# A cross-interaction tower: moving a gather behind GpSimd's low half, and laying x1's rows four partitions apart

## What was changed

In GpSimd's loop no gather stands any more between the accumulation of pair 0 and `low(i, k, 3)`. In the even chunk the third gather goes behind that `low`; the fourth, and the first of the other half, behind `low(i, 0, 5)`. The counting semaphore of the gathers becomes two, one per half. x1's rows for layer two lie four partitions apart (4j and 4j+1), so that ScalarE copies all 128 sums with one instruction; the weights are laid out accordingly, the memset of `feat_b` is gone, and `dense` is loaded at the end.

```diff
--- before.py
+++ after.py
@@ -144,9 +144,9 @@
         w1_here, w2_here, dense_here, top_here = sem("w1_here"), sem("w2_here"), sem("dense_here"), sem("top_here")
         w1_ready, w5h_ready, w5_ready = sem("w1_ready"), sem("w5h_ready"), sem("w5_ready")
         w2h_ready, w2m_ready, w2_ready = sem("w2h_ready"), sem("w2m_ready"), sem("w2_ready")
-        feat_zero, ids_summed = sem("feat_zero"), sem("ids_summed")
+        ids_summed = sem("ids_summed")
         row_ready = sem("row_ready")
-        rows_here = sem("rows_here")
+        rows_here = [sem(f"rows_here{part}") for part in range(2)]
         stored0, stored = sem("stored0"), sem("stored")
         fields_here, apart_here = sem("fields_here"), sem("apart_here")
         rot_here = [[sem(f"rot_here{s}_{j}") for j in range(2)] for s in range(2)]
@@ -182,8 +182,8 @@
 
         def repeated(u, first, count):
 
-            at = 64 * u + first
-            return x1[at:at + count, :].unsqueeze(1).to_broadcast([count, REPS, N])
+            at = 4 * first + u
+            return x1[at:at + 4 * count - 3:4, :].unsqueeze(1).to_broadcast([count, REPS, N])
 
 
         @block.sync
@@ -198,8 +198,6 @@
             sp.dma_start(b2_sb[:], b2).then_inc(w1_here, 16)
             sp.dma_start(w2_all, w2).then_inc(w2_here, 16)
 
-            sp.wait_ge(feat_zero, 1)
-            sp.dma_start(feat_b[0:DENSE, :], dense).then_inc(dense_here, 16)
             for dst, src in ((wt3_sb, wt3), (bt1_sb, bt1), (bt2_sb, bt2)):
                 sp.dma_start(dst[:], src).then_inc(dense_here, 16)
 
@@ -228,7 +226,8 @@
                                          repeated(u, 16 * (1 - r), 16)).then_inc(x1_arr_here[s][1], 16)
 
 
-            sp.wait_ge(rows_here, 16 * JG)
+            for part in range(2):
+                sp.wait_ge(rows_here[part], 8 * JG)
             for qp in range(2):
                 for again in range(2):
                     store(sp, 0, qp, again, stored0)
@@ -277,6 +276,9 @@
             sp.wait_ge(z2_ready, PAIRS2 * (CH - 1))
             for dst, src in ((wt1a_sb, wt1a), (wt1b_sb, wt1b), (wt2_sb, wt2)):
                 sp.dma_start(dst, src).then_inc(top_here, 16)
+
+            sp.wait_ge(kept1, CH)
+            sp.dma_start(feat_b[0:4 * DENSE:4, :], dense).then_inc(dense_here, 16)
             sp.wait_ge(y_ready, 2)
             sp.dma_start(y, y_sb).then_inc(y_stored, 16)
             sp.wait_ge(y_stored, 16)
@@ -284,7 +286,6 @@
 
         @block.gpsimd
         def _(pool):
-            pool.memset(feat_b[:], 0.0).then_inc(feat_zero, 1)
             pool.wait_ge(ids_here, 32)
 
             pool.tensor_tensor(ids_sb[:], ids_sb[:], base_sb, op=ALU.add).then_inc(ids_summed, 1)
@@ -301,11 +302,12 @@
                     j = part * (JG // 2) + n
                     pool.indirect_dma_start(gathered[:, j * D:(j + 1) * D], None, table,
                                             bass.IndirectOffsetOnAxis(ap=row_no[:, part, n:n + 1], axis=0)
-                                            ).then_inc(rows_here, 16)
+                                            ).then_inc(rows_here[part], 16)
 
             def store_group(g):
 
-                pool.wait_ge(rows_here, 16 * JG * (g + 1))
+                for part in range(2):
+                    pool.wait_ge(rows_here[part], 8 * JG * (g + 1))
                 for qp in range(2):
                     for again in range(2):
                         store(pool, g, qp, again, stored)
@@ -341,7 +343,8 @@
             pool.wait_ge(row_ready, 2)
             gathers(0)
             gathers(1)
-            pool.wait_ge(rows_here, 16 * JG)
+            for part in range(2):
+                pool.wait_ge(rows_here[part], 8 * JG)
             row_numbers(1, 0)
             row_numbers(1, 1)
             pool.wait_ge(row_ready, 4)
@@ -351,23 +354,24 @@
             store_group(1)
             row_numbers(2, 0)
             def group(i):
+
                 add_leftover(i, 1)
                 pool.wait_ge(stored, 16 * STORES * (i + 1))
                 pool.wait_ge(row_ready, 2 * i + 5)
                 row_numbers(i + 2, 1)
                 gathers(0, 0, 2)
                 add_products(i, 0)
+                low(i, 0, 3)
                 gathers(0, 2, 3)
-                low(i, 0, 3)
+                pool.wait_ge(row_ready, 2 * i + 6)
+                low(i, 0, 5)
                 gathers(0, 3, 4)
-                low(i, 0, 5)
+                gathers(1, 0, 1)
                 add_leftover(i, 2)
-                pool.wait_ge(rows_here, 16 * (JG * (i + 2) + JG // 2))
-                pool.wait_ge(row_ready, 2 * i + 6)
+                pool.wait_ge(rows_here[0], 8 * JG * (i + 3))
                 row_numbers(i + 3, 0)
-                gathers(1, 0, 2)
+                gathers(1, 1, 3)
                 add_products(i, 1)
-                gathers(1, 2, 3)
                 low(i, 1, 3)
                 gathers(1, 3, 4)
                 low(i, 1, 5)
@@ -562,17 +566,14 @@
 
                 act.wait_ge(x1_ready, 2 * i + k + 1)
                 if exists(i, k, 1):
-                    act.wait_ge(kept1, 2 * (2 * i + k))
+                    act.wait_ge(kept1, 2 * i + k)
                 relu_sums(ps1, b1_sb, sums1, slice(0, P), 0, EX // 2)
 
             def sum1_end(i, k):
 
                 relu_sums(ps1, b1_sb, sums1, slice(0, P), EX // 2, EX).then_inc(sum1_done, 1)
                 act.wait_ge(sum1_done, 2 * i + k + 1)
-                for first in (32, 96):
-                    rows = slice(first, first + 32)
-                    act.activation(feat_b[rows, bass.ds((2 * i + k) * EX, EX)], sums1[rows, :],
-                                   ACT.Copy).then_inc(kept1, 1)
+                act.activation(feat_b[:, bass.ds((2 * i + k) * EX, EX)], sums1[:], ACT.Copy).then_inc(kept1, 1)
 
             def sum2(i, k):
 
@@ -625,7 +626,7 @@
 
             high16(0, 0)
             relu1(0, 0)
-            act.wait_ge(dense_here, 64)
+            act.wait_ge(dense_here, 48)
             sum1_begin(0, 0)
             sum1_end(0, 0)
             phase(0, 0)
@@ -761,7 +762,7 @@
             pe.wait_ge(dense_here, 64)
             for half in range(2):
                 cols = slice(half * HALF, (half + 1) * HALF)
-                pe.wait_ge(kept1, 2 * CH)
+                pe.wait_ge(kept1, CH)
                 pe.wait_ge(kept2, CH - 1 if half == 0 else CH)
                 for m in range(4):
                     if half:
@@ -799,7 +800,7 @@
     out["dense"] = np.ascontiguousarray(
         a["dense_ctx"].reshape(2, 2, GROUPS, JG, DENSE).transpose(4, 2, 0, 1, 3).reshape(DENSE, B))
 
-    rows1 = np.r_[0:32, 64:96, 32:64, 96:128]
+    rows1 = np.arange(O).reshape(4, F0).T.reshape(O)
     w1 = a["L0_rec_W1"][rows1].reshape(O, F0, F0)
     t, i, k = np.ix_(np.arange(4), np.arange(F0), np.arange(REPS))
     one, other = i + 0 * t + 0 * k, (i + 4 * t + k) % F0
@@ -821,8 +822,10 @@
     out["b1"], out["b2"] = a["L0_rec_b1"][rows1].reshape(P, 1), a["L0_rec_b2"].reshape(P, 1)
     wt1 = a["W_top1"]
     out["wt1a"] = np.ascontiguousarray(wt1[HID:HID + O])
-    gap = np.zeros((32, TOP1), np.float32)
-    out["wt1b"] = np.concatenate([wt1[HID + O:], gap[DENSE:], wt1[0:32], gap, wt1[32:HID]])
+    out["wt1b"] = np.zeros((O, TOP1), np.float32)
+    out["wt1b"][0:4 * DENSE:4] = wt1[HID + O:]
+    for v in range(2):
+        out["wt1b"][2 + v::4] = wt1[F0 * v:F0 * (v + 1)]
     out["bt1"] = np.ascontiguousarray(a["b_top1"].reshape(4, P).T)
     out["wt2"] = np.ascontiguousarray(a["W_top2"].reshape(4, P, TOP2).transpose(1, 0, 2))
     out["bt2"] = np.ascontiguousarray(a["b_top2"].reshape(2, P).T)
```

## What the kernel has to compute

```python
def _cin_layer(h, h0, W, b):
    Wr = W.reshape(W.shape[0], h.shape[1], h0.shape[1])
    return relu(einsum('bhd,bmd,ohm->bod', h, h0, Wr) + b[None, :, None])
x1 = _cin_layer(h0, h0, W1, b1)                 # h0: (1024, 32, 64), x1: (1024, 128, 64)
direct2 = _cin_layer(x1[:, :64], h0, W2, b2)
z = concatenate([x1[:, 64:], direct2], axis=1).sum(-1)      # (1024, 192)
h = relu(concatenate([z, dense_ctx], axis=1) @ W_top1 + b_top1)
h = relu(h @ W_top2 + b_top2)
y = h @ W_top3
```

## The kernel as it stood

| | |
|---|---|
| time, median of 3 runs | 2149.12 us (2144.79 to 2149.29) |
| the profiled execution's own time | 2146.65 us |
| its span | 2144.9 us |
| PE (TensorE) busy | 2050.4 us, 96% |
| DVE (VectorE) busy | 2018.9 us, 94% |
| ACT (ScalarE) busy | 1696.9 us, 79% |
| POOL (GpSimd) busy | 1535.9 us, 72% |
| L336 POOL z_low, x128 | 591.6 us busy, idle before 85.3, of it 57.8 for ACT z_high L591 |
| L302 POOL gathers, x256 | 610.9 us busy, idle before 65.1 |
| L687 PE z_high,w_high, x1280 | 486.1 us busy, idle before 55.4, all for POOL z_low L336 |

### Its profile

One profiled execution on the slowest core, in us unless ns is written; L12 is line 12 of the kernel. 1 busy time (PEld: TensorE's weight loads), 2 busy tenths in 40 slices (PEclk: granted clock), 3 DMA queues, 4 the chain that ended last, 5 costly groups with the idle time before them and its releaser, 6 DMA issues.

```text
span 2144.9 us, 27325 instructions
## 1 busy us (share of the span) xinstructions
PE 2050.4 (96%) x6876; PEld 1292.8 (60%) x6876; DVE 2018.9 (94%) x915; ACT 1696.9 (79%) x5006; POOL 1535.9 (72%) x833
## 2 busy tenths in 40 slices
PE   4999999999999999999999999999999999999998
PEld 1566666666666666666656666666656666666654
DVE  3999999999999999999999999999999999999991
ACT  2788888888888888888888888888878888878882
POOL 5777877777877777877867877877767877877430
PEclk9999999999999999999999999999999999999999
DMA  7878878778878778878888878778878888888850
GB/s 203 209 197 220 208 195 214 202 192 223 204 205 209 207 200 211 205 205 208 205 195 216 209 200 210 207 195 217 211 197 207 207 195 216 213 202 205 206 125 0
DMA packets 124048, 426.66 MB, mean 199 GB/s; under 512 B 25553, under 2 KB 25937, under 8 KB 115714
## 3 DMA queue, kind: packets, MB, share of 16 engines
q1 hardware_dynamic: 92562, 322.24, 55.0%
q0 software_dynamic: 31472, 104.25, 24.0%
HBM read 195.97 MB, written 12.60 MB: 97 GB/s over the span
## 4 chain that ended last, share of the span: by engine, by line
PE 58%; POOL 25%; issue 8%; DMA 3%; ACT 3%; DVE 2%; SPq 1%; POOLq 0%; ACTq 0%; DVEq 0%
PE ps L687 47%; POOL z_low L336 13%; PE ps L665 9%; POOL gathered L302 8%; POOL zs L328 2%; POOL gates L316 1%; ACT ps L556 1%; DVE z L492 1%; DMA field_rows<-gathered 1%; DMA gathered<-in_table,row_no 1%; ACT z_high L591 1%; PE ps L776 1%; DVE z_low L453 1%; SPq L227 0%; POOL row_no L296 0%
## 5 line engine op out<-in xcount | busy, mean ns | idle before, releaser
L591 ACT ACTIVATE z_high<-z 128x2048 fp32r<-128x2048 f32 x320 | 606.9, 1912 | 132.0 <-DVE z L492 130.2
L302 POOL DMA_INDIRECT gathered<-in_table,row_no x256 | 610.9, 2386 | 65.1 <-issue 51.2
L336 POOL TENSOR_TENSOR z_low<-z,z_high 128x2048 fp32r<-128x2048 f32 x128 | 591.6, 4622 | 85.3 <-ACT z_high L591 57.8
L556 ACT ACTIVATE ps<-ps,b_sb 128x64 f32<-128x64 f32 x2048 | 598.6, 321 | 9.1 <-PE ps L687 9.0
L492 DVE TENSOR_TENSOR z<-x_arr,rot 128x2048 f32<-128x2048 f32 x256 | 580.2, 2287 | 14.6 <-DMA x_arr<-x 12.5
L492 DVE TENSOR_TENSOR z<-x_arr,rot_ps 128x2048 f32<-128x2048 f32 x256 | 573.2, 2280 | 12.2 <-ACT rot_ps L605 12.2
L687 PE MATMUL ps<-z_high,w_high 128*128 128x512 f32 x1280 | 486.1, 461 | 55.4 <-POOL z_low L336 55.4
L556 ACT ACTIVATION_READ_ACCUMULATOR ps<-ps,b_sb 128x1 f32 x2048 | 495.9, 242 | 0.0
L453 DVE TENSOR_TENSOR z_low<-z,z_high 128x2048 fp32r<-128x2048 f32 x192 | 464.3, 2418 | 27.9 <-ACT z_high L591 27.7
L665 PE MATMUL ps<-z,w_sb 128*128 128x512 f32 x1024 | 461.8, 594 | 6.2 <-ACT ps L556 4.4
L687 PE MATMUL ps<-z,w_sb 128*128 128x512 f32 x1024 | 460.3, 592 | 1.0 <-DVE z L492 1.0
(11 more groups left out here) (54 smaller groups left out, 1242.1 us busy)
## 6 DMA issues: line engine op xcount, KB each, us to landing
rot<-field_rows SPq DMA_DIRECT2D x256, 512.0 KB, 6.1
x_arr<-x SPq DMA_DIRECT2D x128, 512.0 KB, 8.3
x_arr<-x SPq DMA_DIRECT2D x256, 256.0 KB, 5.8
zs<-z POOLq DMA_DIRECT2D x64, 1024.0 KB, 10.9
fields<-field_rows SPq DMA_DIRECT2D x63, 512.0 KB, 6.2
leftover<-field_rows SPq DMA_DIRECT2D x64, 256.0 KB, 3.8
z_parts<-leftover POOLq DMA_DIRECT2D x63, 256.0 KB, 3.7
field_rows<-gathered POOLq DMA_DIRECT2D x62, 128.0 KB, 4.6
```

The lines of the kernel that those rows point to most:

```text
L302: pool.indirect_dma_start(gathered[:, j * D:(j + 1) * D], None, table, bass.IndirectOffsetOnAxis(ap=row_no[:, part, n:n + 1], axis=0)).the ...
L336: pool.tensor_tensor(z2_low[:, LOW_SLOT[p], :, :], z[:, SLOT2[p], :, :], z2_high[:, HIGH_SLOT[p], :, :].bitcast(F32), op=ALU.subtract).the ...
L556: last = act.activation(ps[rows, half, at:at + D], ps[rows, half, at:at + D], ACT.Relu, bias=bias[rows, :], accum_out=sums[rows, e:e + 1])
L591: act.activation(z2_high[:, HIGH_SLOT[p], :, :], z[:, SLOT2[p], :, :], ACT.Copy).then_inc(high_ready, 1)
```

## Measured

The kernel now needs 1.3% less time.

The changed kernel took 2120.51 us (2118.8 to 2120.9, 4 runs) against 2147.35 us before: a ratio of 0.9874, 95% interval 0.9857 to 0.9891, 26.8 us less.

The account below looks back on a forecast made before the run. TensorE was taken as the nearly always busy engine, pausing before the pair whose low half GpSimd makes; 32 times 0.78 us, 25 us, off 2147.35 us gave 2124 us, 8 times in 10 between 2106 and 2150.

Parts of the forecast that it names:

- The path: Even chunk: GpSimd's low half, moved ahead of a gather, may begin 0.78 us earlier, shortening TensorE's pause before that pair.
- The size: Loop: 32 times 0.78 us is 25 us, giving 2124 us.
- the terms: Even chunk: TensorE's pause falls from 1.13 to about 0.35 us, 32 times; odd chunk and the other edits count nothing.
- The odd chunk: TensorE's 0.40 us pause stays, since GpSimd idles 1.47 us for ScalarE's high half and the change is off that path.
- the way to a slower kernel: Late gather holds the odd chunk's row numbers until about 1052, not 1049.06; about 2165 us; slower by over 0.2%: 0.12.
- the step that failed: Layout of x1: the strided source of its spreads lies off the path and is counted at nothing.
- the rival that was not shut out: VectorE, busy 94% of the span, has to follow TensorE's gain; expected to follow, with no chance of its own given.

## Looking back

### Why the prediction came true, and what it missed

**The main cause.** The kernel became 26.8 us faster (2147.35 to 2120.51 us) because TensorE's pause ahead of pair 3, the pair whose low half GpSimd makes, fell from 1.13 to 0.50 us in the even chunk; TensorE's idle time at that place fell from 55.4 to 31.0 us in all. The change has two parts, and in the loop each takes that pause away by itself (with the layout alone two of 30 even pauses stayed long). The new order of the gathers with x1 left in blocks took 2125.2 us (ratio 0.9883 to the kernel before); the new layout with the old order took 2121.33 us (0.9871); both together gave 0.9874. They are substitutes, and their gains in the loop do not add.

**The path: right. The size: right in the sum, with some luck in the terms.** The forecast was 2124 us: GpSimd's low half begins 0.78 us earlier in every second chunk, TensorE's pause shrinks by as much, and 32 times 0.78 is 25 us. The profiled loop gave 23.7 us, but the even pause fell by 0.63 us and not by 0.78, 19.5 us over 30 even chunks. The odd chunks, which the forecast left as they were, gave 3.9 us, and the start of the kernel, counted at nothing, 3.1 us. That a pause reaches the end nearly one for one is borne out: with two gathers put ahead of the even low half in the changed kernel, the even pause grew by 0.55 us and the time, taken once, by 16.6 us, close to 32 times 0.55. TensorE's own work, 31.28 us per chunk at the full granted clock, did not change.

**The odd chunk: right that its usual pause stays (0.40 before, 0.38 after), wrong that the change has no part there.** Five of 29 odd pauses were over 0.9 us before and none after. With the even chunk's order changed alone the kernel took 2138.29 us, half of the gain: the fourth gather, issued later, held the odd chunk's row numbers (for 1.43 us in the group looked at), and the odd pause was over 0.9 us in 19 of 29 chunks. The prediction had named this hold as the way to a slower kernel. It does occur under the old layout, also with the whole new order (45.0 us of waits for gathers in the loop), but there the odd chunk has no gather left ahead of its low half, its low half still came 2.21 us early, and no odd pause was long. So the rest of the new order, which moves the odd chunk's gathers too, is worth the 13 us between 2138.29 and 2125.2.

**The layout: the step that failed.** The prediction counted nothing for the strided source of x1's spreads, as lying off the path. Alone it gave the whole gain. It is the spacing and not the single copy of the sums: with the rows back in blocks and all else of that kernel kept, the time was 2148.27 us (0.9992).

In the first chunk the spreads are on the path: VectorE waits for them, and its first product of layer two began at 51.06 us before and at 47.42 after, at 45.1 to 47.4 in the three kernels with the spacing and at 49.5 to 52.0 in the five with blocks. This start is what the layout adds to the new order: TensorE began pair 3 of the first chunk at 71.21 us with that order and blocks, at 68.39 with the spacing too. In the loop VectorE waited for them once, for 0.4 us, before and never after, so there they end no wait, but GpSimd's stores of the gathered rows run on the same DMA engines. The sync queue's issue of the last four spreads of a chunk and GpSimd's issue of its four stores; before, then after:

```profile
1002.10 9.32 SPq L227 DMA_DIRECT2D x_arr<-x  x4
1011.11 2.30 POOL L181 DMA_DIRECT2D field_rows<-gathered  x4 [0.88 <-DMA gathered<-in_table,row_no]
```

```profile
1051.13 5.83 SPq L225 DMA_DIRECT2D x_arr<-x  x4
1061.26 2.30 POOL L181 DMA_DIRECT2D field_rows<-gathered  x4 [1.74 <-DMA gathered<-in_table,row_no]
```

In these groups the spreads were still being issued when the stores were before; after, they were all out 4.3 us ahead. With the spacing the sync queue's packets took 48.4% of the engines' time instead of 55.0%, the stores landed in 2.4 instead of 4.6 us (median), and GpSimd's wait for them ahead of the row numbers fell from 64.7 to 0.4 us in all. With blocks again and the old order it was 68.0 us, and the stores took 4.6 us. So the spacing makes the stores land sooner; that it does so by the shorter time of the packets fits these numbers and was not tried apart.

The Trainium skill, page "SBUF — State Buffer", section "Door 1: The DMA port swizzle", says that a DMA's bandwidth depends on how many of 16 ports its partitions reach, and that a port serves two groups of four neighbouring partitions. By its table 32 neighbouring partitions reach 8 ports, and 32 partitions four apart reach all 16. The trace agrees in direction (55.0% to 48.4%, and the first two spreads of a chunk landed in 6.2 instead of 8.3 us; the four behind them landed in 7.0 instead of 5.8 us from their issue, but were issued sooner one behind another); no run counted ports.

**How two microseconds of store become a whole step.** The timelines of GpSimd and VectorE in the kernel before:

```profile
1018.59 1.81 POOL L296 COPY row_no<-ids_sb 128x4 int32 x1 [1.73 <-DMA field_rows<-gathered]
```

```profile
1018.07 4.49 DVE L492 TENSOR_TENSOR z<-x_arr,rot 128x2048 f32<-128x2048 f32 x2
...
1026.88 2.29 DVE L453 TENSOR_TENSOR z_low<-z,z_high 128x2048 fp32r<-128x2048 f32 x1
```

And VectorE's with the layout alone:

```profile
998.36 2.28 DVE L457 TENSOR_TENSOR z_low<-z,z_high 128x2048 fp32r<-128x2048 f32 x1
...
1007.16 2.29 DVE L496 TENSOR_TENSOR z<-x_arr,rot 128x2048 f32<-128x2048 f32 x1
1009.37 2.29 DVE L457 TENSOR_TENSOR z_low<-z,z_high 128x2048 fp32r<-128x2048 f32 x1
```

In the kernel before, GpSimd's copy of the row numbers ended at 1020.40, as VectorE went from one product to the next, and the gather that delayed the low half was issued at 1027.46, 0.58 us after VectorE had begun an instruction, and ended at 1030.11, 0.94 us after that instruction (1029.17). With the layout alone the copy ended at 1000.68, with VectorE's instruction of 998.36; the gather was issued at 1008.56, before VectorE's instruction of 1009.37 had begun, took 1.83 instead of 2.65 us, and ended 0.94 us after the instruction of 1007.16. Counted back from the start of TensorE's pause, it ended 5.78 us ahead instead of 3.55. The 2.23 us between them are the distance at which VectorE's instructions follow each other (1007.16 and 1009.37): GpSimd moves in steps of 2.2 us here, and a store that lands in time seems to win a full step. The Trainium skill, "SBUF — State Buffer", section "SBUF: two separate sides", states that VectorE with two SBUF inputs and a GpSimd operation that reads SBUF hold a shared pair of ports in turn, each for a whole instruction; these rows agree, for the copies ended under 0.1 us and the gathers 0.94 us behind the end of a VectorE instruction with two inputs from SBUF.

**What stays open.** That the earlier stores act through the even chunk's row numbers is read from the traces, and not shown by taking that wait away: the run made for it put a one-element operation behind the wait, which itself ended with a VectorE instruction, so the gathers stood where they had been and the time did not move (1.0006).

VectorE is the rival that was not shut out. Its instructions also became 34 us shorter in all (2018.9 to 1984.6 us busy), its low halves (464.3 to 443.0) and its products of the fields (350.9 to 334.9) above all, which ran beside GpSimd's low halves; whether the time would have fallen without that was not tried. Some of it came back as waiting for ScalarE in the loop; before, then after (us in total, times, longest):

```profile
DVE z L492 <- ACT rot_ps L605: 9.3, 24, 0.4
```

```profile
DVE z L496 <- ACT rot_ps L606: 20.2, 56, 0.4
```

### What to carry to other kernels

When a change has two parts, price each as if it stood alone: a DMA that ends no wait in the loop still runs on the same engines as one that does, and two parts that cure the same wait pay once. An operation that is moved off one chunk's path must be followed to the next wait that needs its landing. Of an engine that moves in steps set by another one, a delay is priced by the step, and not by its length. A pause that is read at one place of a trace is a sample: add it up over the loop before it goes into a sum.

### What the runs showed of the hardware

- The sync queue's DMAs, the spreads of x1 among them, took 55.3% of the DMA engines' time with x1's rows in blocks of 32 partitions and 48.7% with the rows four partitions apart, at equal packets and bytes, in two kernels that differ in the spacing alone. GpSimd's stores landed in 4.6 and 2.4 us (median).
- A gather of GpSimd in the kernel before took 0.94 us at its shortest, 2.65 us at the median and 3.08 us at the longest. The eight between 1020 and 1070 us ended 0.85 to 0.95 us behind the end of a VectorE instruction.
- At the places shown, an operation on one element (0.42 us) and copies of 128x4 numbers (1.66 and 1.81 us) ended within 0.1 us of the end of a VectorE instruction.
